# Attention over a graph's edges: the segment sums as float32r products of a value split in two, one turn later

### What is the reference?

```python
alpha = jnp.einsum('ehq,qk,ehk->eh', q[dst], Wdot, k)
amax = jax.ops.segment_max(alpha, dst, num_segments=n)
ealpha = jnp.exp(alpha - amax[dst])
denom = jax.ops.segment_sum(ealpha, dst, num_segments=n)
attn = ealpha / denom[dst]
out = jax.ops.segment_sum(attn[..., None] * v, dst, num_segments=n)
```

### Which lines change?

`weighted` is rounded to float32r by ScalarE (`value_hi`), and VectorE subtracts that from it and rounds the rest (`value_lo`). `spot` is written as float32r, in which 0 and 1 are exact. TensorE multiplies `spot` by both parts into the same PSUM columns, two float32r matmuls where there was one float32 matmul (which the profile shows as two instructions). `weighted`, `value_hi` and `value_lo` have one buffer each. The sums of group j are taken one turn later, and with them the copy out of PSUM and the store; the pipeline has one more iteration.

```diff
-        weighted = pair("weighted", [P, K, D])
-        spot = pair("spot", [P, K, P])
+        weighted = sb("weighted", [P, K, D])
+        value_hi = sb("value_hi", [P, K, D], FR)
+        value_lo = sb("value_lo", [P, K, D], FR)
+        spot = pair("spot", [P, K, P], FR)
...
-        ITERATIONS = range(-1, N + LAG + 1)
+        ITERATIONS = range(-1, N + LAG + 2)
...
             def spread_out(j, i):
-                pe.wait_ge(v_weighted, j + 1)
+                pe.wait_ge(a_high, j + 1)
+                pe.wait_ge(low_cut, j + 1)
...
                 for k in range(K):
-                    mm = nc.tensor.matmul(turn_ps[:, k // GT, k % GT * P:(k % GT + 1) * P], spot[j % 2][:, k, :],
-                                          weighted[j % 2][:, k, :], start=True, stop=True)
+                    into = turn_ps[:, k // GT, k % GT * P:(k % GT + 1) * P]
+                    nc.tensor.matmul(into, spot[j % 2][:, k, :], value_hi[:, k, :], start=True, stop=False)
+                    mm = nc.tensor.matmul(into, spot[j % 2][:, k, :], value_lo[:, k, :], start=False, stop=True)
                 mm.then_inc(p_seg, 1)
...
-                if on(j):
-                    spread_out(j, i)
+                if on(j - 1):
+                    spread_out(j - 1, i)
...
+            def cut_high(j):
+                act.wait_ge(v_weighted, j + 1)
+                if j >= 1:
+                    act.wait_ge(p_seg, j)
+                    act.wait_ge(low_cut, j)
+                nc.scalar.copy(value_hi[:], weighted[:]).then_inc(a_high, 1)
...
             for i in ITERATIONS:
                 if on(i - LAG - 1):
-                    keep_rows(i - LAG - 1)
+                    cut_high(i - LAG - 1)
+                if on(i - LAG - 2):
+                    keep_rows(i - LAG - 2)
...
+            def cut_low(j):
+                dve.wait_ge(a_high, j + 1)
+                dve.wait_ge(v_weighted, j + 1)
+                if j >= 1:
+                    dve.wait_ge(p_seg, j)
+                nc.vector.tensor_tensor(value_lo[:], weighted[:], value_hi[:].bitcast(F32), ALU.subtract).then_inc(low_cut, 1)
...
             def finish_values(i, j):
...
-                if j >= 2:
-                    dve.wait_ge(p_seg, j - 1)
-                nc.vector.tensor_tensor(weighted[j % 2][:].rearrange("e k d -> e (k d)"),
+                if j >= 1:
+                    dve.wait_ge(a_high, j)
+                    dve.wait_ge(low_cut, j)
+                nc.vector.tensor_tensor(weighted[:].rearrange("e k d -> e (k d)"),
...
                 if on(i):
                     gate(i)
+                if on(j - 1):
+                    cut_low(j - 1)
                 if on(j):
                     find_spots(j)
```

More of the change, by code:

```diff
@@ L2347, in edge_attention @@
         v_spot, v_lw, v_weighted = sem("v_spot"), sem("v_lw"), sem("v_weighted")
+        a_high, low_cut = sem("a_high"), sem("low_cut")
         v_top, v_most, v_drop, v_lsum = sem("v_top"), sem("v_most"), sem("v_drop"), sem("v_lsum")
@@ L2433, in _ @@
             for i in ITERATIONS:
-                if on(i - LAG - 1):
-                    store(i - LAG - 1)
+                if on(i - LAG - 2):
+                    store(i - LAG - 2)
                 if i >= 0 and i % BATCH == 0 and i // BATCH < NBATCH:
@@ L2515, in turn_weights @@
                     pe.wait_ge(a_hid, i + 1)
-                if i - LAG - 1 >= 0:
-                    pe.wait_ge(a_out, i - LAG)
+                if i - LAG - 2 >= 0:
+                    pe.wait_ge(a_out, i - LAG - 1)
                 if n >= 1:
```

### What did one profiled run look like?

One profiled execution on the slowest core, in us unless ns is written; L12 is line 12 of the kernel. 1 busy time (PEld: TensorE's weight loads), 2 busy tenths in 40 slices (PEclk: granted clock), 3 DMA queues, 4 the chain that ended last, 5 costly groups with the idle time before them and its releaser, 6 DMA issues. The chain is left out here.

```text
span 4899.0 us, 73399 instructions
## 1 busy us (share of the span) xinstructions
PE 4175.8 (85%) x26457; PEld 3132.9 (64%) x26457; DVE 3288.7 (67%) x4064; ACT 1962.3 (40%) x2683; POOL 2173.5 (44%) x2049
## 2 busy tenths in 40 slices
PE   3666647999999999994799999999999999999514
PEld 3555536888888888874366666666666666666412
DVE  6888855554555555434588888888888888888427
ACT  4565534555555555431233333333333333333102
POOL 4555520000000000004777777777777777776251
PEclk8777778999999999995899999999999999999855
DMA  7999997888887888432677777777777777777350
GB/s 98 86 88 89 83 85 244 251 247 260 241 262 243 252 249 244 142 101 57 176 207 204 205 207 204 203 202 203 207 205 201 204 205 205 202 200 202 115 61 27
DMA packets 1013703, 877.70 MB, mean 179 GB/s; under 512 B 705371, under 2 KB 811239, under 8 KB 1013217
## 3 DMA queue, kind: packets, MB, share of 16 engines
q1 hardware_dynamic: 951409, 742.04, 63.5%
q0 software_dynamic: 61936, 130.95, 13.0%
HBM read 594.87 MB, written 277.52 MB: 178 GB/s over the span
## 5 line engine op out<-in xcount | busy, mean ns | idle before, releaser
L2467 POOL DMA_INDIRECT e_x_rows<-x_table,src_s x1616 | 1644.7, 1018 | 552.4 <-issue 451.7
L1186 PE MATMUL acc<-t_wide,scaled 128*128 128x512 f32 (+1 forms) x6370 | 1418.6, 384 | 24.6 <-DVE t_wide L1278 24.6
L1186 PEld LDWEIGHTS acc<-t_wide,scaled 128*128 128x128 f32 x6370 | 1157.3, 188 | 268.6 <-issue 24.9
L1278 DVE CAST t_wide<-t_ring 128x1792 fp32r<-128x1792 uint8 x490 | 535.6, 1093 | 691.5 <-PE acc L1186 691.5
L1221 ACT CAST t_wide<-t_ring 128x1280 fp32r<-128x1280 uint8 (+1 forms) x490 | 646.7, 1320 | 645.6 <-PE acc L1186 645.6
L1652 POOL MEMSET l_wdot<- 64x64 f32 x1 | 0.1, 145 | 1462.3 <-POOLq L1384 1462.3
L581 PE MATMUL lists_rows_ps<-lists_hot_lo,lists_hot_hi 128*128 128x196 fp8e4 x3200 | 405.4, 297 | 248.2 <-issue 97.5
L581 PEld LDWEIGHTS lists_rows_ps<-lists_hot_lo,lists_hot_hi 128*128 128x128 fp8e4 x3200 | 353.8, 115 | 297.2 <-issue 127.5
L2646 ACT COPY e_out_rows<-e_turn_ps 128x1024 f32<-128x1024 f32 x202 | 204.7, 1013 | 681.9 <-PE e_turn_ps L2507 652.0
L360 ACT CAST lists_staged<-lists_rows_ps 128x784 uint8<-128x784 f32 x400 | 308.2, 826 | 298.1 <-PE lists_rows_ps L581 201.9
L2507 PE MATMUL e_turn_ps<-e_weighted,e_spot 128*128 128x128 f32 x3232 | 414.4, 281 | 10.9 <-DVE e_weighted L2738 10.8
(11 more groups left out here) (262 smaller groups left out, 5131.6 us busy)
## 6 DMA issues: line engine op xcount, KB each, us to landing
sums_table<-e_out_rows SPq DMA_DIRECT2D x202, 576.0 KB
t_ring<-adjacency_bytes SPq DMA_DIRECT2D x245, 400.0 KB, 3.6
t_ring<-adjacency_bytes SPq DMA_DIRECT2D x245, 384.0 KB, 4.1
q_first<-hop_zeros_q SPq DMA_DIRECT2D x101, 512.0 KB, 4.8
e_sh<-parts_sh SPq DMA_DIRECT2D x404, 128.0 KB
e_ea<-parts_ea SPq DMA_DIRECT2D x404, 128.0 KB
e_q_rows<-q_first SPq DMA_DIRECT2D x404, 128.0 KB
e_same<-same_row SPq DMA_DIRECT2D x404, 128.0 KB
```

What stands on the lines that cost most here:

```text
L1186: mm = nc.tensor.matmul(acc[c][:, 0:n], U[p][:, b, :], wide[m % WIDE_RING][:, lo:lo + n], start=(b == 0 and p == 0), stop=(b == NB - 1 and ...
L1278: nc.vector.tensor_copy(wide[m % WIDE_RING][:, 0:SHARE], ring[m % RING][:, 0:SHARE]).then_inc(wide_dve, 1)
L2467: nc.gpsimd.indirect_dma_start(x_rows[i % XR][:, g * GT + t, :], None, x1_table, bass.IndirectOffsetOnAxis(ap=src_ix[:, at:at + 1], axis=0 ...
```

### What were the times without the change?

| what | value |
|---|---|
| time, median of 3 (lowest to highest) | 4909.87 us (4902.25 to 4910.86) |
| profiled execution: its time, its span | 4901.63 us, 4899.0 us |
| attention stage | about 2390 to 4610 us of the span |
| busy in 3200 to 3300 us: PE, DVE, ACT, POOL | 98.5%, 81.6%, 35.0%, 74.0% |
| granted clock of TensorE there | 1.00 of 2.4 GHz |
| two turns in a row: start of the sums of L2507 | 3314.71 and 3325.48 us, 10.77 us apart |
| the 16 instructions of L2507 in a turn | 2.05 us |
| ScalarE's copy of the sums (L2646); end of it to the next transposes of rows (L2580) | 1.01 us; 1.78 us |
| VectorE's `find_spots` (L2719), 1,024 elements from SBUF | 1.21 us |
| VectorE's three operations of `find_most`, every fourth turn | 1.79 us |

### Did it help?

The kernel now needs 1.4% more time.

The changed kernel took 4976.78 us (median of 6, 4973.94 to 4981.06), the kernel before beside it 4907.96 us. The ratio is 1.0143, 95% interval 1.013 to 1.0156: 69 us slower. The profiled execution took 4982.79 us, 81 us over the profiled one of before (4901.63 us), since the one fell high and the other low in its spread; differences within the stage are read from these two traces.

What follows compares the result with a forecast made beforehand. TensorE, 98.5% busy in the attention stage, was taken as the bound. 4910 us plus 15 for the sums, 50 for ScalarE's copy and 20 for VectorE gave 4995 us, range 4870 to 5080.

Steps and rivals of the forecast that it cites:

- The wait for ScalarE: Attention stage, every fourth turn: the high cut delays the copy freeing the PSUM tile; TensorE waits 1.0 us more, 50 us.
- The sums cost 0 to 40 us more: Sums of each turn: 16 float32r instructions at 128 to 140 ns, 0 to 0.2 us more per turn, say 15 us.
- Each instruction still loads its weights: Sums of each turn: instructions stay 16, and a float32r weight load is as long as a float32 one, 188 against 191 ns.
- VectorE's ninth operation: Attention stage: 1.2 us more VectorE work per turn, about 93% busy; TensorE waits some 0.4 us per four turns, 20 us.
- instructions 80 ns apart: Sums: hidden weight loads save 0.75 us a turn, 150 us; less 70 us of waits, 4830 us; faster overall 0.19.
- 213 ns each: Sums: narrow float32r streams run at a quarter rate, near 5260 us; called a smaller chance, without a number.

### Why was the prediction right in direction and size, and where two of its terms were not?

The main cause: the change makes ScalarE run a 1.05 us rounding copy between the end of a turn's sums and the copy that frees their PSUM tile. In every fourth turn TensorE's transposes of the softmax weights start right behind that copy, in a stage where TensorE is otherwise busy almost throughout. Its wait went from 0.29 to 1.28 us, 49 times: 49 x 0.99 = 48 us of the 69 by which the kernel got slower (4908 to 4977 us). With such a copy alone added to the kernel before, the time rose by 50 us (ratio 1.0102, 1.0085 to 1.0119); with the changed kernel's two copies in the other order, the wait was 0.30 us, no stretch at half clock was left, and the ratio fell from 1.0143 to 1.0053.

The rest of the balance, from the traces: 15 stretches of TensorE at half its clock x 1.63 us (a turn of 14.30 against 12.67 us) = 24 us; VectorE in the turn with the maxima (the one in four in which it also scans the scores), 0.07 us (10.80 against 10.73 in the turns without scans or weights) x 49 = 3 us; the float32r sums, 0.05 us less per turn in about 200 turns, -10 us; together 65 us, and the loop lengthened by 65.4. The longer drain behind the loop (the time from its last turn to the last sum) adds 8. That is 73 us for the two profiled executions, where the medians differ by 69; single executions of either kernel spread over 7 to 9 us.

The steps, as the prediction put them:

- *The wait for ScalarE, 1.0 us in 50 turns, 50 us.* Right: 48 us. The three other turns of a batch had 1.8 us of slack before the next use of the tile, and took the second copy without a wait of 0.3 us or more.
- *The sums cost 0 to 40 us more, say 15, since a narrow float32r instruction comes every 128 to 140 ns.* Wrong in sign: 10 us less. The instructions start about 112 ns apart, and those of the kernel before did so too; what fell is the distance from the first to the second, from 213 to 163 ns. The float32r instruction was also taken to be shorter, 221 against 281 ns; in this place it is not (275 to 281 ns). The 128 ns came from 2.05 us / 16; but the 2.05 us hold the whole length of the last instruction and that longer first distance. The 140 ns came from counts of matmuls in two stretches of the propagation, with 226 ns for a wide one in both. Where narrow ones stand between them the wide ones start about 231 ns apart: the trace repeats six wide and one narrow every 1500 ns, and 1500 - 6 x 231 leaves 114 ns for the narrow one.
- *Each instruction still loads its weights, so the sums gain little.* Right: with half the moving columns the starts stayed 0.11 us apart, so the columns are not what paces them; what was left unchanged is the load of 128 columns. That the load is the pace was not tried by shortening it. The Trainium skill, page "TensorE: Matmul & The Clock Gate", section "LDWEIGHTS (loading the stationary operand)", puts a load at the weights' columns divided by 1.2 in ns; by that an estimate for 128 of them is 107 ns. The measured distance of 112 ns lies close to it, while a single load shows as 192 ns in the profile and overlaps the next.
- *VectorE's ninth operation makes TensorE wait 0.4 us per batch (four turns), 20 us.* Too large for this kernel: 3 us in the loop. With that operation cut to an eighth the turn with the maxima went from 10.80 to 10.73 us. The wait did come, at 0.4 us per batch and 19 us in all, once the two copies on ScalarE were swapped and the operation started later.
- *Left out: the clock.* 24 us. All terms of the prediction assumed the full clock that the kernel before holds through the loop. Four runs bound the cause. The same wait with float32 sums (1.29 us): no stretch at half clock. Float32r sums with a wait of 0.30 us (the two copies swapped) or 0.85 us (the rounding copy cut in halves): none. Float32r sums over half the columns with the wait of 1.28 us: 32 stretches in place of 15, and 11 of them with no such wait within 30 us before them. What in the float32r sums counts is not shown, nor why 15 of 46 waits brought a fall and 31 did not.
- *Left out: the drain.* One turn more, with two cuts and a copy in a row: 8 us.

The total of 4995 us stood 18 us over the measured 4977. That it came so near is in part luck, as the wrong sizes offset each other: 25 us too much for the sums, 17 for VectorE and 2 for the wait, against 32 left out for the clock and the drain. 4995 + 32 - 25 - 17 - 2 = 4983 us, within 2 us of the highest of the six times. The way by which it might have ended faster, instructions 80 ns apart, did not come: they are 112 ns apart. Nor did the other, 213 ns each.

### What carries over to other kernels?

Splitting a float32 product into two float32r products saved next to nothing here, where each instruction loads 128 weight columns for 128 moving ones: the number of loads stays, and 16 instructions took 2.00 us in place of 2.05. The extra copy on a mostly idle ScalarE was free in three turns of four and cost 1 us of TensorE's time in the fourth, where it stood ahead of the copy that frees a PSUM tile; look for the turn in which the next user starts right behind that copy (here a wait of 0.29 us showed it), not at the engine's busy share. To read the pace of a run of matmuls, take the distance of two starts in its middle: the whole time divided by the count holds the last one's length and a longer first distance, and gave 128 ns for 112.

### What did the runs show of the hardware?

- TensorE's clock fell to half (1.2 of 2.4 GHz) for 3.41 us at waits as short as 1.28 us, in a stretch of 2120 us in which TensorE idled some 20 us outside these waits. Fifteen of 46 such waits brought a fall when the sums were float32r, and none of 48 when they were float32, at equal busy time (2040.8 and 2040.1 us) and an equal wait. With float32r matmuls over half the columns (busy 2040.4 us) 32 stretches came, 11 of them without such a wait: TensorE had been busy 5.19 of the 5.20 us before one of them. The busy share in the profile therefore does not tell how close the clock is to falling. The Trainium skill, page "TensorE: Matmul & The Clock Gate", section "What's actually happening", says that a hardware monitor sets the gate by how busy the array has been recently. The counts agree that what ran just before matters, but not with the busy time of the profile as its measure.
- A float32r matmul of 128x128x128 in a stream with weight loads shows as 275 to 281 ns, as does a float32 one, and one over 64 columns as 277 to 279 ns; the one behind a wide matmul in the propagation shows as 221 ns. The length shown is not the price: the three kinds in the sums all start 112 ns apart behind the first.
- ScalarE rounds 1,024 elements per partition from SBUF to float32r in 1.05 us and copies as many out of PSUM in 1.01 us; VectorE subtracts and rounds them in 1.22 us. In the profile a float32 product of 128 columns is two instructions and a float32r one is one.
